# Layer 0 of the next group of batches between the last steps: four buffers of x, the candidate in rh's buffer, layer norms split over rounds, b0 added on VectorE

### What does this kernel compute?

```python
def layernorm(x, eps=1e-5):                     # over the last axis
    m, v = mean(x), var(x)
    return (x - m) / sqrt(v + eps)

# x: 16 x 1024 x 128, adj: 1024 x 1024 (its own values; about 1.6% are non-zero)
h = relu(layernorm(x))
x = x + adj @ (h @ W0) + b0                     # layer 0
h = relu(layernorm(x))                          # layer 1, five steps of a gated recurrence
for _ in range(5):
    m = adj @ h
    av = concat([m, m])
    u3 = h @ u3_w.T + u3_b
    z = sigmoid(av @ w3_w.T + w3_b + u3)
    r = sigmoid(av @ w4_w.T + w4_b + u3)
    hv = tanh(av @ w5_w.T + w5_b + (r * h) @ u5_w.T + u5_b)
    h = (1 - z) * h + z * hv
return x + h
```

### What was edited?

- `all_rounds` now puts layer 0 of the next group's slot 1 between the last step of slot 0 and the last step of slot 1, so both layer 0 rounds are followed by a last step, which closes them.
- x has four buffers: three tiles and the place in `area` where the candidate was. The candidate is now written to `rh`. All loads of x go straight to their own buffer, the second load of slot 1 is gone, and the loads are issued in steps 0 and 1 of the group before.
- Since candidate and sums share `rh`, `evacuate` waits for the new state of the round before (`h_ready`) where it waited for `rh_lo_done`. On ScalarE the first `evacuate` of a round now stands behind all three `candidate`s.
- The addition of b0 moves from GpSimd to VectorE, after the steps (2, slot 1) and (4, slot 0).
- Normalisation on ScalarE goes in pieces of one or two quarters between other work, and statistics, roundings and sums of the layer norms are placed in other rounds.
- In layer rounds TensorE runs both waiting gate products after `K_A0`, and `K_A1` in two halves around `K_S3`.

```diff
-        cand = area[:, 3, :, :]
...
-        xr = [sb(f"xr{k}", [P, 2 * BLOCKS, D]) for k in range(3)]
+        xr = [sb(f"xr{k}", [P, 2 * BLOCKS, D])[:, :, :] for k in range(3)]
+        xr.append(area[:, 3, :, :].rearrange("p q n -> p (q n)").rearrange("p (b d) -> p b d", d=D))
...
         m_sum = rh
+        cand = rh
...
                     layer(p + 1, 0)
                 step(p, END, 0)
-                step(p, END, 1)
                 if p + 1 < GROUPS:
                     layer(p + 1, 1)
+                step(p, END, 1)
 
         def final(p):
             return p == GROUPS - 1
 
         def layer_before(p, t, slot):
 
-            if slot == 0 and t == 0:
-                return p, 1
-            if slot == 0 and t == END and not final(p):
-                return p + 1, 0
+            if slot == 0 and t == 0 and p == 0:
+                return 0, 1
+            if t == END and not final(p):
+                return p + 1, slot
             return None
...
                 n = n_layer(p, slot)
-                if n >= 3:
-                    sp.wait_ge(stored[n % 3], 16 * (n // 3))
-                sp.dma_start(xr[n % 3][:, :, :].rearrange("p (n b) d -> p n (b d)", n=2),
-                             x_dram[:, batches(p, slot), :]).then_inc(x_loaded[n % 3], 16)
-
-            def load_ysc(p):
-                sp.wait_ge(n_lo_done[0], 4 * n_layer(p, 0) + 4)
-                sp.dma_start(ysc[:, :, :].rearrange("p (n b) d -> p n (b d)", n=2),
-                             x_dram[:, batches(p, 1), :]).then_inc(ysc_loaded, 16)
+                if n == 3:
+                    sp.wait_ge(t_lo_done, KS * HB)
+                if n >= 4:
+                    sp.wait_ge(stored[n % 4], 16 * (n // 4))
+                sp.dma_start(xr[n % 4].rearrange("p (n b) d -> p n (b d)", n=2),
+                             x_dram[:, batches(p, slot), :]).then_inc(x_loaded[n % 4], 16)
...
-                bias_x(p, 0)
-                moments(pool, p, 0, 1)
-                moments(pool, p, 1, 0)
-                bias_x(p, 1)
-                moments(pool, p, 1, 1)
+                for layer in range(2):
+                    for slot in range(2):
+                        moments(pool, p, layer, slot)
 
         @block.tensor
...
+            def rest_of_layer(p, slot):
+
+                layer_product(p, slot, K_S1)
+                layer_product(p, slot, K_S2)
+                layer_product(p, slot, K_A1, range(HB // 2))
+                layer_product(p, slot, K_S3)
+                layer_product(p, slot, K_A1, range(HB // 2, HB))
+                layer_product(p, slot, K_B1)
+                layer_product(p, slot, K_S4)
...
+                    s = n_step(p - 1, END, 0) if slot == 1 else n_step(p - 1, END - 1, 1)
                     layer_product(p, slot, K_A0)
                     v_product(s, 2)
-                    layer_product(p, slot, K_S1)
-                    layer_product(p, slot, K_S2)
                     v_product(s, 1)
-                    for k in LAYER_ORDER[3:]:
-                        layer_product(p, slot, k)
+                    rest_of_layer(p, slot)
...
@@ -856,7 +849,7 @@
                 k, q = ((K_A0, 0), (K_S2, 1), (K_S3, 3))[n]
                 act.wait_ge(prod_done, made(g, k, order))
                 if s > 0:
-                    act.wait_ge(rh_lo_done, 4 * (s - 1) + POS[q] + 1)
+                    act.wait_ge(h_ready, 2 * (s - 1) + 1 + POS[q] // 2)
                 if g > 0:
                     act.wait_ge(m_lo_done, 4 * (g - 1) + POS[q] + 1)
                 nc.scalar.activation(m_sum[:, q, :], ps_a[:, :], ACT.Copy).then_inc(evac_done, 1)
...
-                    t = END if slot == 1 else END - 1
-                    s = n_step(p - 1, t, 1)
+                    t, other = (END, 0) if slot == 1 else (END - 1, 1)
+                    s = n_step(p - 1, t, other)
                     candidate(s, 3)
+                    candidate(s, 2)
+                    candidate(s, 1)
                     evacuate(g, s + 1, 0, LAYER_ORDER)
-                    candidate(s, 2)
+                    round_h(s, other, 0)
+                    evacuate(g, s + 1, 1, LAYER_ORDER)
+                    round_h(s, other, 1)
                     if slot == 1:
-                        round_n(p, 1, 0, 0)
-                        round_n(p, 1, 0, 1)
-                    round_h(s, 1, 0)
-                    evacuate(g, s + 1, 1, LAYER_ORDER)
-                    candidate(s, 1)
-                    if slot == 1:
-                        round_n(p, 1, 0, 2)
+                        normalise(p, 1, 0, range(2))
                     evacuate(g, s + 1, 2, LAYER_ORDER)
-                    round_h(s, 1, 1)
+                    if slot == 0:
+                        round_s(p - 1, t, other, 0)
+                        normalise(p, 0, 1, range(2))
                     round_m(g, 0, LAYER_ORDER)
                     round_m(g, 3, LAYER_ORDER)
                     round_m(g, 2, LAYER_ORDER)
+                    if slot == 0:
+                        round_s(p - 1, t, other, 1)
                     round_m(g, 1, LAYER_ORDER)
...
+                    if slot == 1:
+                        normalise(p, 1, 0, range(2, 4))
...
                     candidate(s - 1, 3)
-                    evacuate(g, s, 0)
+                    if steps_ahead(p, t, slot, 2, 0):
+                        normalise(p + 1, 0, 0, range(1))
+                    if steps_ahead(p, t, slot, 2, 1):
+                        normalise(p + 1, 0, 0, range(2, 3))
                     candidate(s - 1, 2)
                     candidate(s - 1, 1)
+                    evacuate(g, s, 0)
                     round_h(s - 1, 1 - slot, 0)
...
                         round_n(p, 1, 1, 3)
-                    if steps_ahead(p, t, slot, 2, 1):
-                        normalise(p + 1, 0, 0, range(2))
-                    if steps_ahead(p, t, slot, 3, 0):
-                        round_n(p + 1, 0, 0, 0)
-                        round_n(p + 1, 0, 0, 1)
-                    if steps_ahead(p, t, slot, END, 1):
-                        normalise(p + 1, 1, 0, range(2))
+                    if first0:
+                        normalise(p, 1, 1, range(1))
                     round_h(s - 1, 1 - slot, 1)
                     evacuate(g, s, 1)
...
-                    if steps_ahead(p, t, slot, 2, 1):
-                        normalise(p + 1, 0, 0, range(2, 4))
-                    if steps_ahead(p, t, slot, END, 1):
-                        normalise(p + 1, 1, 0, range(2, 4))
-                    if before_t < END:
-                        round_s(p, before_t, 1 - slot, 1)
...
                 else:
                     if t == 0:
                         round_n(p, 1, 0, 3)
+                    if t == END and slot == 0:
+                        normalise(p + 1, 0, 1, range(2, 4))
                     evacuate(g, s, 0)
+                    if t == END and slot == 0:
+                        round_n(p + 1, 0, 1, 0)
+                        round_n(p + 1, 0, 1, 1)
                     evacuate(g, s, 1)
-                    if t == END:
-                        normalise(p + 1, 0, 1)
                 evacuate(g, s, 2)
...
-                if steps_ahead(p, t, slot, 3, 1):
-                    round_n(p + 1, 0, 0, 2)
                 if steps_ahead(p, t, slot, END, 0):
-                    round_n(p + 1, 0, 1, 0)
-                    round_n(p + 1, 0, 1, 1)
+                    round_n(p + 1, 0, 1, 2)
+                if steps_ahead(p, t, slot, END, 1):
+                    round_n(p + 1, 1, 0, 0)
+                if steps_ahead(p, t, slot, 2, 1):
+                    round_n(p + 1, 0, 0, 0)
+                if steps_ahead(p, t, slot, 3, 0):
+                    round_n(p + 1, 0, 0, 1)
                 round_m(g, 2)
...
+            def bias_x(p, slot):
+                n = n_layer(p, slot)
+                dve.wait_ge(b0_in, 16)
+                dve.wait_ge(y_ready[0], 4 * n + 4)
+                nc.vector.tensor_add(xr[n % 4], xr[n % 4], b0_rows[:, :].unsqueeze(1).to_broadcast([P, 2 * BLOCKS, D])
+                                     ).then_inc(x_biased, 1)
+
...
                     sums = False
                     if t == 0:
                         rest_n(p, 1, 0, 3)
-                    if t == END:
-                        statistics0(p + 1, 1)
+                        bias_x(0, 1)
+                    if t == END and slot == 1:
+                        output(p, 0, False, 0)
+                        output(p, 0, False, 1)
                     layer_sum(*before)
-                    if out0:
-                        output(p - 1, 1, False, 0)
-                        output(p - 1, 1, False, 1)
+                    if t == END and slot == 0:
+                        rest_n(p + 1, 0, 1, 0)
+                        rest_n(p + 1, 0, 1, 1)
+                    if t == END and slot == 1:
+                        output(p, 0, True, 0)
...
+                if out0 and not final(p):
```

(122 more changed lines are left out.)

129 lines of the change are left out of this document (60 added, 69 removed).

### What does the profiler show before the change?

One profiled execution on the slowest core, in us unless ns is written; L12 is line 12 of the kernel. 1 busy time (PEld: TensorE's weight loads), 2 busy tenths in 40 slices (PEclk: granted clock), 3 DMA queues, 4 the chain that ended last, 5 costly groups with the idle time before them and its releaser, 6 DMA issues.

```text
span 1628.0 us, 19931 instructions
## 1 busy us (share of the span) xinstructions
PE 1480.0 (91%) x6951; PEld 675.2 (41%) x6951; DVE 1263.5 (78%) x1689; ACT 951.0 (58%) x1470; POOL 181.0 (11%) x396
## 2 busy tenths in 40 slices
PE   4688999999897799999898889999989879999997
PEld 3343344344343344444443334434444434444443
DVE  8865877797687778778778678878778868778777
ACT  5536566765663565756475455666557365665664
POOL 1511003100213001200201300310020310000000
PEclk9899999999999999999999999999999989999999
DMA  4011243223132243224213133332321313322332
GB/s 171 1 26 30 52 91 62 49 56 65 40 88 43 46 94 78 58 55 67 59 34 90 30 88 78 65 65 46 71 46 44 87 30 83 67 55 56 68 59 78
DMA packets 317442, 100.57 MB, mean 62 GB/s; under 512 B 310304, under 2 KB 311200, under 8 KB 317344
## 3 DMA queue, kind: packets, MB, share of 16 engines
q1 hardware_dynamic: 315616, 98.64, 28.3%
q10 hardware_dynamic: 1728, 0.66, 0.2%
HBM read 16.39 MB, written 8.39 MB: 15 GB/s over the span
## 4 chain that ended last, share of the span: by engine, by line
PE 61%; DVE 19%; ACT 10%; issue 6%; POOL 3%; DMA 0%; ACTq 0%; SPq 0%; DVEq 0%; POOLq 0%
PE ps_a L580 20%; PE ps_c L580 11%; PE ps_u L624 5%; PE ps_u L628 5%; PE ps_u L626 5%; ACT ysc L820 5%; PE ps_b L580 4%; PE ps_v L624 3%; PE ps_v L626 3%; PE ps_v L628 3%; DVE area L1215 2%; DVE area L1219 2%; DVE nx_lo L1175 2%; DVE rh L1204 1%; DVE area L1221 1%
## 5 line engine op out<-in xcount | busy, mean ns | idle before, releaser
L580 PE MATMUL ps_a<-t_hi,nx_hi 128*128 128x512 f16 x640 | 250.1, 391 | 54.1 <-ACT rh L862 31.5
L580 PE MATMUL ps_a<-t_lo,nx_hi 128*128 128x512 f16 x640 | 250.0, 391 | 0.0
L580 PE MATMUL ps_a<-t_hi,nx_lo 128*128 128x512 f16 x640 | 250.0, 391 | 0.0
L871 ACT ACTIVATE m_hi<-rh 128x512 f16<-128x512 f32 x144 | 90.2, 628 | 164.6 <-DVE rh L1204 164.6
L862 ACT ACTIVATE rh<-ps_a 128x512 f32<-128x512 f32 x144 | 85.0, 590 | 158.0 <-PE ps_a L580 158.0
L1254 DVE TENSOR_TENSOR rh<-rh,area 128x512 f32<-128x512 f32 x160 | 109.3, 692 | 77.0 <-ACT rh L880 73.2
L1209 DVE SCALAR_TENSOR_TENSOR m_lo<-rh,m_hi 128x512 f16<-128x512 f32 x144 | 111.6, 779 | 73.6 <-ACT m_hi L871 68.5
L1215 DVE SCALAR_TENSOR_TENSOR area<-area 128x1024 f32<-128x1024 f32 x80 | 110.8, 1385 | 62.2 <-ACT area L875 62.2
L840 ACT ACTIVATE h_hi<-area 128x1024 f16<-128x1024 f32 x78 | 82.1, 1052 | 121.9 <-DVE area L1221 121.9
L875 ACT ACTIVATE area<-ps_v,bias,w_inv 128x512 f32<-128x512 f32 x160 | 123.9, 775 | 47.4 <-PE ps_v L628 47.4
L1258 DVE TENSOR_TENSOR rh_lo<-rh,rh_hi 128x512 f16<-128x512 f32 x160 | 110.0, 688 | 39.8 <-ACT rh_hi L893 38.6
(11 more groups left out here) (173 smaller groups left out, 3047.3 us busy)
## 6 DMA issues: line engine op xcount, KB each, us to landing
xr<-in_x_dram SPq DMA_DIRECT2D x8, 1024.0 KB, 5.2
out_dram<-xr SPq DMA_DIRECT2D x7, 1024.0 KB, 4.0
area<-in_adj_dram SPq DMA_DIRECT2D x8, 512.0 KB, 8.4
ysc<-in_x_dram SPq DMA_DIRECT2D x3, 1024.0 KB, 5.2
nx_hi<-s SPq DMA_TRANSPOSE x128, 2.5
nx_lo<-s SPq DMA_TRANSPOSE x128, 2.5
nx_hi<-h_hi SPq DMA_TRANSPOSE x96, 2.4
nx_lo<-h_lo SPq DMA_TRANSPOSE x96, 2.5
```

What stands on the lines that cost most here:

```text
L580: last = nc.tensor.matmul(o[:, :], a[:, PLACE[k], j, :], b[:, k, j, :], start=(opens and j == 0 and n == 0), stop=(j == HB - 1 and n == 2) ...
```

### What were the times without the change?

| | |
|---|---|
| median of 3 runs | 1631.22 us (1630.46 to 1631.99) |
| the profiled execution | 1629.81 us, span 1628.0 us |
| TensorE matmul (PE) | 1480.0 us busy, 91%, 6951 instructions |
| VectorE (DVE) | 1263.5 us, 78%, 1689 |
| ScalarE (ACT) | 951.0 us, 58%, 1470 |
| GpSimd (POOL) | 181.0 us, 11%, 396 |
| chain that ended last | PE 61%, DVE 19%, ACT 10%, issue 6%, POOL 3% |
| mean granted clock of TensorE | 0.968 |

### What happened to the run time?

Change in run time: -3.3%.

The changed kernel takes 1576.91 us (median of 4 runs, 1575.6 to 1579.38), against 1630.84 us of the kernel before measured beside it (4 runs, 1627.57 to 1631.99). The ratio is 0.9674, 95% interval 0.9662 to 0.9685: 54 us faster. The profiled execution took 1576.86 us, its span is 1575.1 us.

What follows compares the result with a forecast made beforehand. TensorE was taken to bound the kernel, losing time where groups change. Per change, 32 us gained less 12 us of cost gave 20 us net, 60 us in all: 1631 - 60 = 1571 us, range 1545 to 1602 us.

Steps and rivals of the forecast that it cites:

- 20 us net: At each of three changes of groups: 32 us gained less 12 us of cost, 60 us in all.
- 36 us lost per change: Where groups change, TensorE loses about 26 us idle and some 10 us to a granted clock of 0.94.
- 26 us idle: TensorE's idle time in 180 us at a change of groups, its matmuls filling 154; 20 us counted as removed.
- 10 us at a low clock: Work TensorE loses at a change of groups with the granted clock at 0.94; 8 us counted as removed.
- The wait of 5.72 us: At a change of groups: a bank copy stood behind sixteen normalising instructions on ScalarE; half now run a round earlier.
- The wait of 4.21 us: At a change of groups: TensorE waits for ScalarE behind normalisation, which the change splits.
- The wait of 5.45 us: At a change of groups: follows a VectorE new-state operation of 5.54 us (average 1.39) while GpSimd added b0.
- the 4 us forecast for it: Gain per change inside the steps from GpSimd no longer adding b0.
- The gross gain of 32 us: Per change of groups: 20 us of idle time, 8 us of clock, 4 us for the GpSimd addition.
- the cost of 12 us: Per change: in some five rounds extra VectorE work makes the state late and TensorE waits 1 to 5 us.
- The slack of 1 us in a plain round: Bank copy waiting for the new state ends near 617.0, its matmul starts at 618.01, so plain steps stay unchanged.
- the strongest way to the other side: No slack: each of 40 steps waits about 1.7 us for its bank, the clock falls, 1640 us; slower given 0.07.

### Why was the prediction right, and where its account was not?

**The cause of the gain.** The kernel loses time where one group of batches gives way to the next, three times in all; a group's five steps are numbered 0 to 4, each run for slot 0 and then for slot 1, and layer 0 of the next group stands among the last of them. The largest part of the gain comes from the place of layer norm 1 for slot 1. The new order of the rounds closes layer 0 of that slot in step (4, slot 1), a whole round before the step that starts from it. So the statistics on VectorE, the moments on GpSimd (mean and inverse deviation of each row), sixteen normalising operations on ScalarE and the low parts (what rounding to fp16 leaves) fit beside other work. Before, they all fell into step (0, slot 0), just ahead of their use: the moments took 14.3 us, their first operation alone 4.54 us beside VectorE's work, and ScalarE stood idle for them. In the changed kernel they are ready at 473.70 us, 23 us before the first normalising operation (496.67 us). First two rows of the kernel before, then one of the changed kernel:

```profile
509.09 4.54 POOL L321 TENSOR_TENSOR mean<-stats 128x16 f32<-128x16 f32 x1 [21.20 <-DVE stats L1153]
...
523.42 3.18 ACT L820 ACTIVATE ysc<-xr,shift,rstd 128x128 f32<-128x128 f32 x8 [2.16 <-POOL shift L348]
```

```profile
473.48 0.22 POOL L348 TENSOR_TENSOR shift<-mean,rstd 128x16 f32<-128x16 f32 x1
```

With the statistics and the pieces of that norm moved a round later the changed kernel took 1608.3 instead of 1576.9 us: 31 us of the 54. Early moments for layer norm 0 of slot 1, which the fourth buffer of x allows, are worth 10 us (1588.8 us with the statistics late, 1578.7 us with them early, both with the norm in one piece). b0 on VectorE is worth 8 us (1584.8 us with it back on GpSimd). The three add up to 49 us. With all three undone together the kernel took 1631.8 us, the time before: the new order of the rounds and the buffers, taken together, gain nothing by themselves. They make room.

**The time.** 1571 us was forecast, 1576.9 us measured, inside 1545 to 1602 us. Per change of groups the forecast was 20 us net, the traces show 18.5 to 19.3 us; the 2 us lost behind the last step weren't in the sum. That the two nets lie so close is in part luck: the gain was put 8 us too high and the cost 7 us too high, as said below.

**What bounds it, and 36 us lost per change.** Right: TensorE's matmuls are the same 6951, plain rounds (those that wait for nothing) the same 31.08 us, and all of the gain is idle time and low clock at the changes of groups, apart from the round in the middle of a group. But less of it went than forecast. Of 26 us idle 20 should go and of 10 us at a low clock 8; in the four stretches of the first change, costs included, idle time fell by 11.1 us (26.5 to 15.4) and busy time by 2.9 us.

**The wait of 5.72 us, said to be for a bank copy behind sixteen normalising operations on ScalarE.** The wait went, but the reason was wrong. With sixteen of them in one piece in the same place and the moments early, TensorE waited 0.84 us there and the kernel took 1578.7 us. In the trace before, ScalarE stood idle for 4.76 us ahead of them, until GpSimd had the moments (7.05 us of work, from 408.74 to 415.79 us). The forecast didn't read this row:

```profile
415.83 4.34 ACT L820 ACTIVATE ysc<-ysc,shift,rstd 128x128 f32<-128x128 f32 x11 [4.76 <-POOL shift L348]
```

With the statistics late again the wait was 3.00 us.

**The wait of 4.21 us, said to be normalisation that is now split.** The same miss, and here it concerns the main cause. The kernel before already made these sixteen operations in two pieces of eight (from 523.42 and 530.35 us), and the first of them waited for moments. What the change moves is the round in which the norm is made. The forecast priced this as one wait of 4.21 us and the new order of the rounds not at all, where the norm's place is 10.3 us per change with what hangs on it (the wait of 3.65 us for low parts behind it, and the clock).

**The wait of 5.45 us and GpSimd's addition.** The mechanism was right. With b0 on VectorE in the kernel before, the wait fell to 1.13 us, and the round in the middle of a group fell from 36.9 to 32.8 us, the 4 us forecast for it. With GpSimd's addition of 4.52 us back in the changed kernel, two operations of VectorE that take 1.36 us took 5.15 us, and ended 1.15 us after GpSimd's. The Trainium skill (SBUF — State Buffer, "Who interferes with whom") says that a VectorE instruction with two SBUF inputs contends with a GpSimd instruction that reads SBUF, and calls the port pair that they share an exclusive lock; the trace agrees (5.15 us instead of 1.36). The cost on VectorE was 2.28 us, forecast 2.5. But what it is worth hangs on where it stands. Moved alone, in the kernel before, it gave 18 us, 5.9 per change: VectorE's own 2.29 us stood ahead of the statistics of layer norm 1 there, these ended 11.9 instead of 9.6 us after the step's start, and the wait of 4.21 us behind them grew to 6.48 us. Undone alone in the changed kernel it costs 8 us, since only one of GpSimd's two additions per group then meets work that TensorE needs soon.

**The gross gain of 32 us and the cost of 12 us.** Both too large. The shorter stretches give 23.8 us per change (5.1 in layer 0 of slot 0 with its step, 12.9 in layer 0 of slot 1 with the step that closes it, 5.8 in the round in the middle), the longer ones cost 5.1 us (0.8, 0.8, and 3.5 in step (0, slot 1)). Most ends of rounds with extra work on VectorE cost little. Sixteen statistics take 3.18 us and not 4, and the two rounds behind them took 31.1 to 31.3 us. The round of 31.9 us stands behind sums and low parts of layer norm 0 for slot 0 at the end of step (3, slot 0). And the 3.5 us aren't VectorE's work alone: with 2.1 us of it taken away the round fell by 0.6 us, as ScalarE's roundings stand right behind.

**The slack of 1 us in a plain round.** Right, and shown: with the candidate written to rh's buffer in the kernel before, and the bank copies waiting for the new state, plain rounds stayed at 31.08 us. But sharing the buffer isn't cheap by itself: in the old order it cost 41 us, all at the changes of groups, with a wait of 11.95 us for the second half of a state. The forecast called plain rounds the strongest way to the other side; the layer rounds were the dangerous ones. In the changed kernel, with another order of work there, no wait in a layer round is over 1.91 us.

**How far the runs go.** The part of 31 us rests on a run that moved the statistics and, with them, the pieces of the same norm; what each alone is worth wasn't tried. Part of it is the run's own: two waits of 1.01 and 1.18 us behind sixteen statistics in one piece, which the kernel before didn't have in that step. The run with all three undone has them too, so that the order of the rounds and the buffers gain nothing is shown for this placing of the statistics only. Nor was the new order run without the shared buffer, so a gain of the one may hide a loss of the other.

### What carries over to other kernels?

When an engine waits behind a block of work, look whether that block itself started late: a row in which the engine idled ahead of the block names the real cause, and splitting the block then gains little (1576.9 us split, 1578.7 us in one piece). A chain that hops over three engines (statistics, moments, normalising, low parts) belonged a whole round ahead of its use here, and a buffer more or another order of rounds was worth what it let the kernel start early. Undo the parts one by one and then together, and compare where each one stands: the same addition on another engine was worth 18 us in the old order and 8 us in the new, and a buffer shared in the old order cost 41 us.

### What did the runs show of the hardware?

- An addition on GpSimd (128x2048, float32, both inputs in SBUF) took 4.5 us (up to 4.87 us in the kernel before, beside VectorE's work), on VectorE 2.28 us. The Trainium skill (GPSIMD Engine Reference, "3.1 Elementwise — side-by-side cycle accounting") has 4497 and 2293 ns for this; the traces agree.
- The two engines hold each other up both ways. VectorE's pair of operations that took 5.15 us instead of 1.36 us beside this addition is the one. For the other, in the kernel before a first operation of GpSimd on 16 columns took 4.54 us, to 513.63 us, instead of 0.23 us, while VectorE ran two-input operations up to 513.54 us. With layer norm 1 of slot 1 a round later in the changed kernel it took 2.28 us (the row below) beside VectorE's 2.35 us from 504.34 us.
- The price of a chain of small operations on GpSimd isn't a constant: the same 23 operations for one set of moments took 7.05 us in the kernel before beside VectorE's statistics and sums with one tensor in SBUF (from 408.74 us), 14.3 us where the additions of two tensors in SBUF stood beside them (from 509.09 us), and 17.6 us in step (1, slot 1) of the changed kernel (from 595.52 us).

```profile
504.51 2.28 POOL L321 TENSOR_TENSOR mean<-stats 128x16 f32<-128x16 f32 x1 [88.38 <-DVE stats L1179]
```
